# Decoder layer with two attentions and a cross-attention layer: the step tables written out item by item, with products of the identity ahead of 20 TensorE steps

**Trace summary.** One profiled execution on the slowest core, in us unless ns is written; L12 is line 12 of the kernel. 1 busy time (PEld: TensorE's weight loads), 2 busy tenths in 40 slices (PEclk: granted clock), 3 DMA queues, 4 the chain that ended last, 5 costly groups with the idle time before them and its releaser, 6 DMA issues.

```text
span 981.0 us, 21973 instructions
## 1 busy us (share of the span) xinstructions
PE 879.7 (90%) x7962; PEld 737.0 (75%) x7962; DVE 659.7 (67%) x1417; ACT 545.0 (56%) x1096; POOL 256.7 (26%) x545
## 2 busy tenths in 40 slices
PE   3686879999999999999999999999999999989773
PEld 2665667787878788888888787878878888778762
DVE  3367475859596867778695959686777869555431
ACT  3354545465666565665746565656566574735332
POOL 6000001113141313232222214132323232323242
PEclk9679999999999999999999999999999999979785
DMA  5533332121221313131112112131313121101000
GB/s 176 193 119 105 112 104 98 43 80 61 66 86 38 114 37 116 37 110 40 64 50 96 52 64 84 36 113 36 113 36 114 38 59 52 56 15 54 4 12 22
DMA packets 74624, 71.25 MB, mean 73 GB/s; under 512 B 17632, under 2 KB 67408, under 8 KB 74560
## 3 DMA queue, kind: packets, MB, share of 16 engines
q1 hardware_dynamic: 74560, 70.39, 22.3%
HBM read 22.85 MB, written 9.24 MB: 33 GB/s over the span
## 4 chain that ended last, share of the span: by engine, by line
PE 54%; DVE 24%; issue 10%; ACT 9%; DMA 1%; POOL 1%; SPq 0%; DVEq 0%; ACTq 0%; POOLq 0%
PE mring L1209 14%; PE ring L1209 10%; DVE mx_sa L1049 9%; PE od L1316 6%; PE ring L1302 6%; PE down_ps L1349 5%; PE ring L1282 4%; ACT probs L858 3%; PE mring L1378 2%; DVE late_b L1067 1%; DVE late_a L1102 1%; DVE late_a L1096 1%; PE ring L1217 1%; DVE hT_a_lo L1023 1%; PE mring L1454 1%
## 5 line engine op out<-in xcount | busy, mean ns | idle before, releaser
L858 ACT ACTIVATE probs<-ring 128x1024 f32<-128x1024 f32 (+1 forms) x192 | 190.9, 1024 | 35.9 <-PE ring L1302 35.1
L1049 DVE TENSOR_REDUCE mx_sa<-ring 128x4 f32<-128x1024 f32 x128 | 152.9, 1212 | 9.8 <-PE ring L1282 9.8
L621 POOL TENSOR_TENSOR hidT_lo<-late_a,hidT_hi 128x256 fp32r<-128x256 f32 x128 | 94.6, 739 | 218.1 <-ACT hidT_hi L885 218.1
L875 ACT ACTIVATE late_a<-mring 128x256 f32<-128x256 f32 x128 | 48.6, 380 | 94.3 <-PE mring L1209 80.7
L1054 DVE TENSOR_REDUCE mx_ca<-ring 128x4 f32<-128x308 f32 x128 | 54.9, 471 | 66.4 <-PE ring L1282 66.2
L1102 DVE SCALAR_TENSOR_TENSOR late_a<-late_a,mring 128x256 f32<-128x256 f32 x128 | 52.7, 412 | 55.9 <-ACT late_a L875 55.9
L1282 PE MATMUL ring<-pk_sa 63*128 63x256 f32 x512 | 65.3, 336 | 21.4 <-DVE mx_sa L1049 6.8
L1349 PE MATMUL down_ps<-down_hi,hidT_hi 128*128 128x256 f32 x256 | 79.4, 310 | 0.0
L1282 PEld LDWEIGHTS ring<-pk_sa 63*128 63x128 f32 x512 | 39.4, 191 | 47.9 <-DVE mx_sa L1049 11.2
L1349 PE MATMUL down_ps<-down_lo,hidT_hi 128*128 128x256 f32 x256 | 72.1, 282 | 0.0
L1349 PE MATMUL down_ps<-down_hi,hidT_lo 128*128 128x256 f32 x256 | 72.0, 281 | 0.0
(11 more groups left out here) (276 smaller groups left out, 2266.6 us busy)
## 6 DMA issues: line engine op xcount, KB each, us to landing
pk_sa<-qkT SPq DMA_DIRECT2D x96, 256.0 KB, 2.7
qpk_ca<-qkT SPq DMA_DIRECT2D x48, 256.0 KB, 2.6
x_sb<-x SPq DMA_DIRECT2D x16, 256.0 KB, 3.2
x_res<-x SPq DMA_DIRECT2D x16, 256.0 KB, 2.9
out<-o_sb SPq DMA_DIRECT2D x16, 256.0 KB, 2.5
kpk_ca<-k_ca SPq DMA_DIRECT2D x48, 77.0 KB, 2.5
vz_ca<-v_ca SPq DMA_DIRECT2D x16, 154.0 KB
v_ca<-v_all SPq DMA_DIRECT2D x4, 512.0 KB, 3.8
```

Source lines behind the costliest of these rows:

```text
L621: nc.gpsimd.tensor_tensor(hidT[1][:, m % HID, :], hid[:, m % 2, :], hidT[0][:, m % HID, :].bitcast(F32), ALU.subtract).then_inc(S["hidlo"] ...
L858: nc.scalar.activation(granule(g, tag)[0:rows_, i0:i0 + 2, :, :].rearrange("p i h t -> p h i t"), ring_tile(("E", tag, k))[0:rows_].rearra ...
L1049: nc.vector.tensor_reduce(mx[tag][:, :, :, k].rearrange("p q h -> p h q"), ps[:].rearrange("p h (q t) -> p h q t", t=T), AX_X, ALU.max).th ...
```

**Starting point.**

| | before |
|---|---|
| median of 3 runs | 982.31 us |
| profiled execution, its time | 982.89 us |
| profiled execution, its span | 981.0 us |
| mean granted TensorE clock | 0.954 |
| TensorE busy | 879.7 us (90%) |
| VectorE busy | 659.7 us (67%) |
| ScalarE busy | 545.0 us (56%) |
| GpSimd busy | 256.7 us (26%) |

**Computes.**

```python
# layer 0
h = residual + attention(rms(x), rms(x), sa_wq, sa_wk, sa_wv, sa_wo)      # 16 heads of 16
h = h + attention(rms(h), ctx, ca_wq, ca_wk, ca_wv, ca_wo)                # 77 keys
h = h + (silu(rms(h) @ w_gate) * (rms(h) @ w_up)) @ w_down                # inner width 1024
# layer 1
nX, nF = layernorm(ctx), layernorm(h)
attended = softmax(nF @ nX.T * scale) @ nX
g = gelu(attended @ fc1_w.T + fc1_b)                                      # 4 wide
cross = g @ fc2_w.T + fc2_b
nc = layernorm(cross)
out = nF + gamma2 * (cross + gamma1 * softmax(nc @ nc.T * scale) @ nc)
```

**Change tried.** The hardware loop goes. A sequence of (step, item) pairs is made for each engine from its table, sorted by the place that each pair has in time, and all of it is written out. The table `MOVED` can shift one pair alone, and it is empty here. The last user of a ring's tile is looked up in that sequence. The table `IDLE` names 20 pairs of TensorE, ahead of which 1 to 20 products of the 128 x 128 identity with itself are issued, 113 in all: 59 at items 0, 1 and 2, and 54 at items 14 and 15. They write a bank that nothing uses then (`od` or `down_ps`; outside the earliest ones they wait for a semaphore that says so), and what they compute isn't read. All five tables of steps have new orders; that of TensorE is shown.

```diff
     "pe": """
-        f2@-4 gu.5@-2 gk.3@0 gv.3@0 E.ca.0@-1 E.ca.1@-1 gk.1@1 gk.4@-1 gu.6@-2 gT.1@3 gu.7@-2 gv.1@1 E.ca.2@-1 E.ca.3@-1 pv.ca.0@-1 S.sa.0@1 dnp.3@-2
-        pv.ca.1@-1 S.sa.1@1 gk.0@4 xT@-3 dnp.4@-2 wo.sa@0 dnp.5@-2 gT.2@1 gT.4@0 s2@-3 dnp.6@-2 dnp.7@-2 wo.ca@-1 nXT@-2 S.sa.2@1 S.sa.3@1 kt@4 mT2@-3 v.sa@1
-        S.sa.4@1 T.mlp@-1 e2@-3 gv.0@4 S.sa.5@1 S.sa.6@1 gu.0@-1 u2@-3 S.sa.7@1 T.ca@0 gu.1@-1 maxT.sa@1 qk.ca@0 kg@3 gv.2@1 gu.2@-1 E.sa.0@1 gv.4@0 E.sa.1@1
-        gu.3@-1 nFT@-2 gT.3@1 dnp.0@-1 E.sa.2@1 E.sa.3@1 pv.sa.0@1 dnp.1@-1 E.sa.4@1 S.ca.0@0 fT@-3 sc@-2 S.ca.1@0 E.sa.5@1 pv.sa.1@1 E.sa.6@1 S.ca.2@0
-        dnp.2@-1 S.ca.3@0 pT@-2 T.sa@2 gT.0@5 gu.4@-1 maxT.ca@0 gk.2@1 E.sa.7@1 h4@-2 qk.sa@2 pv.sa.2@1 pv.sa.3@1
+        gu.5@-2 f2@-4 pv.sa.2@0 pv.sa.3@0 E.ca.0@-1 E.ca.1@-1 gk.4@-1 gT.3@0 dnp.3@-2 gu.6@-2 gu.7@-2 gk.2@0 E.ca.2@-1 gT.1@1 E.ca.3@-1 pv.ca.0@-1 kg@1
+        S.sa.0@1 dnp.4@-2 S.sa.1@1 gv.3@0 gk.1@1 pv.ca.1@-1 xT@-3 wo.sa@0 S.sa.2@1 dnp.5@-2 dnp.6@-2 gv.4@-1 gT.4@0 s2@-3 dnp.7@-2 gv.1@1 wo.ca@-1 S.sa.3@1
+        nXT@-2 mT2@-3 S.sa.4@1 gk.3@0 v.sa@1 T.mlp@-1 e2@-3 S.sa.5@1 S.sa.6@1 gu.0@-1 S.sa.7@1 u2@-3 T.ca@0 gT.2@1 gu.1@-1 maxT.sa@1 dnp.0@-1 qk.ca@0 gu.2@-1
+        E.sa.0@1 E.sa.1@1 gu.3@-1 gk.0@3 gT.0@9 nFT@-2 gv.2@1 E.sa.2@1 E.sa.3@1 dnp.1@-1 pv.sa.0@1 E.sa.4@1 S.ca.0@0 gv.0@3 fT@-3 sc@-2 S.ca.1@0 E.sa.5@1
+        pv.sa.1@1 E.sa.6@1 S.ca.2@0 dnp.2@-1 S.ca.3@0 pT@-2 T.sa@2 kt@2 gu.4@-1 maxT.ca@0 h4@-2 E.sa.7@1 qk.sa@2
     """,
...
-MIN_AHEAD = min(a for e in STEPS for _, a in STEPS[e])
-MAX_AHEAD = max(a for e in STEPS for _, a in STEPS[e])
 ONCE = ("wl", "ls", "lb", "ws", "fc", "pm", "fold", "km", "kt", "kg", "cl", "gT", "gk", "gv", "sk", "sv")
-FIRST, LAST = 2 - MIN_AHEAD, B - 1 - max(a for e in STEPS for step, a in STEPS[e] if step[0] not in ONCE)
+MOVED = {
+}
+
+
+def sequence(engine):
+
+
+    size = len(STEPS[engine])
+    places = []
+    for k, (step, ahead) in enumerate(STEPS[engine]):
+        shifts = MOVED.get((engine, ".".join(map(str, step))), {})
+        for n in range(1 if step[0] in ONCE else B):
+            places.append((n - ahead + (k + 0.5) / size + shifts.get(n, 0), k, step, n))
+    return [(step, n) for _, _, step, n in sorted(places)]
+
+
+SEQUENCE = {e: sequence(e) for e in ORDER}
+IDLE = {
+    ("gk.0", 0): 20, ("gv.1", 0): 1, ("S.sa.7", 0): 3, ("E.sa.0", 0): 9, ("E.sa.7", 0): 6, ("pv.sa.3", 0): 2, ("S.sa.0", 1): 8, ("wo.sa", 0): 1,
+    ("S.sa.7", 1): 4, ("E.sa.2", 1): 1, ("pv.sa.1", 1): 1, ("maxT.ca", 0): 2, ("S.sa.3", 2): 1, ("T.mlp", 15): 12, ("gu.0", 15): 2,
+    ("nFT", 15): 3, ("pT", 15): 3, ("f2", 14): 16, ("xT", 15): 14, ("mT2", 15): 4,
+}
 MRING_STEPS = ("gu", "nFT", "nXT", "sc", "pT", "h4", "xT", "s2", "mT2", "e2", "u2", "fT", "f2")


 def users(engine, wanted):

-    return [(step, ahead) for step, ahead in STEPS[engine] if wanted(step)]
+    return engine, [step for step, _ in STEPS[engine] if wanted(step)]


 RINGS = {
-    "ring": (2, users("pe", lambda s: s[0] in ("qk", "v", "wo", "maxT", "S", "E") or s[0] == "T" and s[1] != "mlp")),
...
+    "ring": (2, *users("pe", lambda s: s[0] in ("qk", "v", "wo", "maxT", "S", "E") or s[0] == "T" and s[1] != "mlp")),
...
+def last_users(ring):
+
+    tiles, engine, used = RINGS[ring]
+    latest, found = {}, {}
+    for step, n in SEQUENCE[engine]:
+        if step in used:
+            tile = used.index(step) % tiles
+            found[step, n] = latest.get(tile)
+            latest[tile] = step, n
+    return found
+
+
+LAST_USERS = {ring: last_users(ring) for ring in RINGS}
...
-    return not isinstance(n, int) or n >= back
+    return n >= back
...
-        def before(ring, step, n):
-
-            tiles, used = RINGS[ring]
-            k = [u for u, _ in used].index(step)
-            same = [i for i in range(len(used)) if (i - k) % tiles == 0]
-            for i, wrap in [(i, 0) for i in reversed(same) if i < k] + [(i, 1) for i in reversed(same)]:
-                shift = used[i][1] - used[k][1] - wrap
-                if not isinstance(n, int) or 0 <= n + shift < B:
-                    return used[i][0], n + shift
-            return None
...
-            last = before(ring, step, n)
+            last = LAST_USERS[ring][step, n]
...
-        def run(eng, engine, todo):
-
-            def one(it):
-                for (name, *args), ahead in STEPS[engine]:
-                    n = it + ahead
-                    if not isinstance(n, int) or 0 <= n < B:
-                        todo[name](n, *args)
-
-            for it in range(-MAX_AHEAD, FIRST):
-                one(it)
-            with eng.Fori(FIRST, LAST) as it:
-                one(it)
-            for it in range(LAST, B - MIN_AHEAD):
-                one(it)
+        def run(engine, todo, idle=None):
+
+            for (name, *args), n in SEQUENCE[engine]:
+                if idle:
+                    idle(n, name, *args)
+                todo[name](n, *args)
...
+            def idle(n, *step):
+
+                count = IDLE.get((".".join(map(str, step)), n), 0)
+                place = SEQUENCE["pe"].index((step, n))
+                early = place <= SEQUENCE["pe"].index((("pv", "sa", 0), 0))
+                late = place > SEQUENCE["pe"].index((("wo", "ca"), B - 1))
+                if count and late:
+                    pe.wait_ge(S["ca", "o"].sem, S["ca", "o"].at(B - 1, 2))
+                elif count and not early:
+                    pe.wait_ge(s_form, 2)
+                for _ in range(count):
+                    mm(od[:, 0, 0:P] if early or late else down_ps[:, 0, 0:P], ident[:], ident[:], start=True, stop=True)
...
-            run(pe, "pe", {"kt": centred_rows, "kg": gram, "T": transposed, "gT": group_turned, "gk": group_keys, "gv": group_values, "qk": qk, "v": v, "S": scores, "maxT": maxT, "E": shifted,
+            run("pe", {"kt": centred_rows, "kg": gram, "T": transposed, "gT": group_turned, "gk": group_keys, "gv": group_values, "qk": qk, "v": v, "S": scores, "maxT": maxT, "E": shifted,
...
+                     "xT": t_sides, "s2": s2, "mT2": mT2, "e2": e2, "u2": u2, "fT": t_stack, "f2": f2}, idle)
```

**Estimate beforehand.** TensorE was taken to set the pace in the middle, with holes and half clock at the ends. The sum was 982 - 9 (head) - 9 (tail) + 3 (products) - 8 (new orders) = 959 us, range 940 to 979.

**Outcome.** Change in run time: -2.8%.

The kernel takes 954.39 us (median of 4 runs, 952.33 to 956.33); before it took 982.69 us (977.37 to 983.36). The ratio is 0.9721, with an interval of 0.9691 to 0.9751, which is 27 us less by the ratio and 28 us by the two medians. The forecast was 959 us.

A forecast was written before the change was run, and what follows sets the result against it.

The forecast's parts named there:

- the head's clock: From 25 to 150 us, 37.5 us run at half clock; full clock would give at most 18.8 us, 9 us counted.
- the tail's clock: From 850 to 981 us, 52 us run at half clock; full clock would give 10 + 0.5 + 7, 9 us counted.
- new orders in the head: The first 150 us hold 46 us of idle TensorE, of which the new orders were given 6 us.
- the middle: In mid-run TensorE is busy 97 of every 100 us at full clock; new orders there were given 2 us.
- what the products cost: 113 identity products at an estimated 0.18 us, 20 us in all, nearly all in holes; 3 us charged.
- The written-out form: Writing out the loop should be nearly neutral: 250 to 300 us, ahead of most of it, looks like 500 to 600.
- The way to the other side: Orders cost 2 us in about 13 middle periods, half the end gain lost: 998 us; slower by over 1% given 0.08.

**Why the prediction came out right, point by point.**

The sum was 982 us less 9 for the head's clock, 9 for the tail's clock, 6 for new orders in the head and 2 in the middle, plus 3 us for what the products cost: 959 us. Measured were 954.39 us. The total held, but it was put together from wrong parts, and that they added up is luck. By the traces the head gave 16.2 us where 15 were forecast less the cost of its products, the middle 12.7 where 2 were, and the tail 1.6 where 9 were less that cost.

**The main cause is the new order of steps.** With the new orders alone, the loop kept and no products of the identity, the kernel took 963.8 us, a ratio of 0.980 (0.9775 to 0.9825), 20 us of the 27 us. In its trace 8.5 us of that lie ahead of the first output, 11.6 in the ten items behind it and 0.4 in the rest. The products of the identity brought 7 us more (0.9721 with them, 0.9796 without, both written out).

**The middle was said to give 2 us, and gave 12.7.** This is the step that failed. It was read from TensorE being busy 97 of 100 us at full clock, with waits of matmuls of 15 us in 600; from eleven such waits in 600 us it also took an item as 54.5 us, where it was 53.08. But busy isn't full: a matmul whose weight load was held back starts late within a stretch that counts as busy. Before, between the start of the transpose of the maxima and that of the query product of cross-attention there were 0.51 us, as the load waited for the low parts of the normalised rows; after, a part of the down projection stands there, 0.13 us behind the transpose. With this one step put back behind the second-layer transposes, items took 52.15 instead of 51.55 us, and the kernel 958.7 us. With all the old orders written out they took 52.4 to 52.8. So this one place is 0.6 us of the roughly 0.9 to 1.2 us that the orders save in an item, and the hole itself 0.4 us of that. The other places, and the orders of the other four engines, weren't taken apart.

**The written-out form was said to be nearly neutral, and that is a few microseconds off.** A pass of the loop cost 0.33 to 0.65 us with the old orders and 0.37 with the new ones, seven times. With the old orders it brought 0.8% (0.9922, interval 0.989 to 0.9955); with the new orders the ratios with and without the loop are equal within 0.1% (0.980 and 0.9796), where the one trace of the written-out kernel had lost 5.2 us to a halved clock in one item. The Trainium skill, "Runtime: NRT & Kernel Launch", section "Instruction fetch mechanics", says that a taken branch whose target lies outside the pages at hand makes the engine fetch that page before it goes on, and that kernels prefer to be unrolled where possible. The longer passes agree in direction, but no row tells fetching from the waits on registers, which went as well.

**In the head, 15 us were forecast and the first output came 16.2 us earlier.** In the traces with the new orders and no products in the head it comes at 262.5 to 267.0 us against 271.0 before, 4 to 8.5 us, some of it from shorter items; and at 254.8 us with the products, another 8 to 12 us. By the ratios these are worth 5.7 us of the 9 that were given, with intervals that just overlap. From 25 to 150 us the rows have 37.5 us at half clock before, 48 us with the new orders written out and no products, and 13.5 us with them: the orders gained in spite of the clock, and the products gained by it. The first key and value products show the mechanism: with the new orders and without products of the identity they run from 14.36 to 19.61 us, and with 20 products in the hole in front from 14.70 to 17.63 us. The Trainium skill, "TensorE: Matmul & The Clock Gate", section "Part 1: The HAM clock gate (the "warmup" mystery)", says that the default state is throttled and that activity releases the throttle. The trace agrees: these products step at 0.43 us a pair without the filler and 0.24 us with it. The products have to be whole for it: with every one cut to 4 of 128 columns and all loads and waits kept, the key and value products step at 0.43 us again (15.68 to 20.94 us), and the kernel took 973.5 us (0.9877) instead of 954.4 (0.9721), at a clock of 0.937 to 0.948.

**In the tail, 9 us were forecast and 2 came.** The 54 products of the tail alone moved the kernel from 0.9796 to 0.9779, with overlapping intervals, and the stretch from the eleventh output to the end from 179.1 to 177.0 us; in the kernel with all 113 it is 178.6 us. The 3 us charged for the products were too few and misplaced. A product was priced at 0.18 us, from eight records that were read as eight products and are four; it costs 0.22 us at full clock and 0.43 us at half, where most of these begin: 16 of them took 6.0 us, the last few at full clock, and 14 more then 3.1 us. GpSimd had the `sides` (the inputs of the last item's narrow attention) ready at 933.1 us, and TensorE transposed them only at 936.99 us, 3.9 us later; without the products it started them 0.05 us after they were ready (952.31 and 952.36 us). Up to the `sides` the products had gained 2.9 us, and the faster steps behind gave 1.4 us: 13.5 us from there to the end of the span instead of 14.9. Nor did half of the low clock go, as was forecast: 38 us of the tail are still at half clock, of 52. And most of the end is other engines passing small tiles on, which TensorE's clock doesn't shorten: before, TensorE was busy 6.65 of the last 16 us.

**The way to the other side, that orders for the ends cost the middle,** did not happen; the middle gained 12.7 us.

**What to carry to other kernels.**

A TensorE that is 97% busy can still hide about two per cent of an item, as here 0.9 to 1.2 of 53 us: lay milestones once per item, compare start-to-start times of steps and look at the waits of the weight load, not at busy time and matmul waits. Move an independent step in front of a product whose operand arrives late before moving anything else. Here whole products of 128 columns held the clock as filler and ones of 4 columns didn't, at the same price in time. Filler must also end before the next chained operand is ready, counted at half clock (0.43 us each here), if it begins there.

**What the runs showed beyond this.**

The clock can fall to half in the middle of dense work. In two of the eight traces, those of the written-out new orders without products and with products of 4 columns, one item of ten took 56.8 and 56.9 us instead of 51.5, with the clock at 0.50 to 0.64 from about 460 to 470 us and TensorE busy 10 of 10 us. Just before, from 457 to 459 us, TensorE was busy 1.68 and 1.47 of 2 us at 1.00. Both times it struck between the outputs of items 3 and 4; the six other traces kept a clock of 1.00 there. Why there is open.

The granted clock in the profile's rows can be wrong at the start. With the new orders and no products it is given as 1.00 for this window, while the products step at 0.43 us a pair, the step of the stretches at 0.50:

```profile
14.30:19.60 5.30, 5.24 (x24) 1.00 0.33 125
```

What a step costs has to be read from the distance of its instructions there.
